# Retention weights loaded after x and scaled by GpSimd, with tile 0's attention moved into the first period

**Profiler page.** One profiled execution on the slowest core, in us unless ns is written; L12 is line 12 of the kernel. 1 busy time (PEld: TensorE's weight loads), 2 busy tenths in 40 slices (PEclk: granted clock), 3 DMA queues, 4 the chain that ended last, 5 costly groups with the idle time before them and its releaser, 6 DMA issues.

```text
span 793.0 us, 16803 instructions; the slowest of 8 cores (785.8 to 793.0 us)
## 1 busy us (share of the span) xinstructions
PE 684.6 (86%) x6048; PEld 573.8 (72%) x6048; DVE 656.0 (83%) x937; ACT 545.8 (69%) x1083; POOL 44.5 (6%) x83
## 2 busy tenths in 40 slices
PE   0375577999999999999999999999999999999840
PEld 0254254888888888888888888888888888888720
DVE  1796753879999898989898989898989898987865
ACT  0126223769696969787878787878787888878641
POOL 5000000000101010101010101010101010100000
PEclk9978886999999999999999999999999999999955
DMA  8999940003131414141313141314131313121111
GB/s 156 315 288 263 329 144 36 2 1 121 55 121 54 120 55 120 55 120 55 121 54 121 55 121 55 121 54 121 54 111 63 82 67 89 60 107 55 54 53 53
DMA packets 13279, 80.83 MB, mean 102 GB/s; under 512 B 2064, under 2 KB 2064, under 8 KB 4112
## 3 DMA queue, kind: packets, MB, share of 16 engines
q1 hardware_dynamic: 12480, 75.06, 28.6%
q0 software_dynamic: 720, 4.72, 3.7%
HBM read 67.68 MB, written 16.81 MB: 107 GB/s over the span
## 4 chain that ended last, share of the span: by engine, by line
PE 78%; DMA 7%; DVE 6%; ACT 4%; issue 4%; ACTq 0%; DVEq 0%; SPq 0%
PE pb L850 22%; PE pb L880 14%; PE pb L826 13%; PE pb L838 12%; PE pb L883 9%; DMA xr<-x_n 6%; PE pb L860 6%; DVE bnst L564 2%; PE pb L868 2%; DMA Gb<-x_n 1%; ACT h L437 1%; ACT h L424 1%; PE pb L805 1%; DVE Vs L690 0%; ACT h L431 0%
## 5 line engine op out<-in xcount | busy, mean ns | idle before, releaser
L850 PE MATMUL pb<-h,w2b 128*128 128x256 bf16 x1536 | 183.3, 279 | 14.9 <-ACT h L424 13.2
L850 PEld LDWEIGHTS pb<-h,w2b 128*128 128x128 bf16 x1536 | 151.6, 100 | 42.1 <-issue 22.0
L424 ACT ACTIVATE h<-pre,svec_s 128x256 bf16<-128x256 f32 x256 | 115.8, 522 | 43.8 <-DVE pre L669 41.7
L880 PE MATMUL pb<-svb,wtsb 128*128 128x256 bf16 x1024 | 134.5, 275 | 2.0 <-issue 1.8
L826 PE MATMUL pb<-xnb,w1b 128*128 128x256 bf16 x1024 | 126.4, 276 | 0.0
L880 PEld LDWEIGHTS pb<-svb,wtsb 128*128 128x128 bf16 x1024 | 99.6, 98 | 18.0 <-issue 5.9
L826 PEld LDWEIGHTS pb<-xnb,w1b 128*128 128x128 bf16 x1024 | 100.4, 98 | 16.2 <-issue 1.2
L431 ACT ACTIVATE h<-pb,svec_s 128x256 bf16<-128x256 f32 x192 | 78.7, 471 | 38.5 <-PE pb L850 36.6
L883 PE MATMUL pb<-xnb,diag 128*128 128x256 bf16 x640 | 91.9, 274 | 0.0
L838 PE MATMUL pb<-xnb,w1b 128*128 128x256 bf16 x512 | 87.5, 272 | 0.0
L621 DVE TENSOR_TENSOR_SCAN scanb<-a_s,carry,xn 128x256 f32<-128x256 f32 x128 | 83.9, 733 | 0.1
(11 more groups left out here) (108 smaller groups left out, 923.4 us busy)
## 6 DMA issues: line engine op xcount, KB each, us to landing
xn<-x_t SPq DMA_DIRECT2D x16, 1024.0 KB, 6.9
xr<-x_t SPq DMA_DIRECT2D x16, 1024.0 KB, 10.9
y_t<-xr SPq DMA_DIRECT2D x16, 1024.0 KB, 3.9
xr<-x_n SPq DMA_DIRECT2D x7, 1024.0 KB, 21.5
sret<-w_ret_t SPq DMA_DIRECT2D x4, 1024.0 KB, 32.7
MR<-scr_stats SPq DMA_DIRECT2D x14, 256.0 KB, 7.5
Zb<-x_n SPq DMA_DIRECT2D x3, 1024.0 KB, 17.8
Gb<-x_n SPq DMA_DIRECT2D x3, 1024.0 KB, 11.9
```

Source lines behind the costliest of these rows:

```text
L424: act.activation(out=h1[0][:, 2 * j + m, :], in_=pre[:, n % 4, m, :], func=AF.Gelu, bias=svec[:, SV_B1 + 2 * j + m:SV_B1 + 2 * j + m + 1]) ...
L850: i = pe.matmul(out=bank[:, m * TT:(m + 1) * TT], lhsT=w2b[:, cc, e * P:(e + 1) * P], rhs=h1[c == 0][:, cc, :], start=(cc == 0), stop=(cc ...
L880: pe.matmul(out=o, lhsT=wtsb[:, c, e * P:(e + 1) * P], rhs=svb[:, c, :], start=(c == 0), stop=False)
```

**Old kernel.**

| What | Value |
|---|---|
| median of 3 runs | 795.82 us (795.53 to 905.68) |
| profiled execution | 794.59 us; span of its slowest core 793.0 us |
| TensorE, DVE, ScalarE, GpSimd busy | 684.6, 656.0, 545.8, 44.5 us |
| shares of the chain that ended last | PE 78%, DMA 7%, DVE 6%, ACT 4% |
| DMA busy share by 40 slices | 8999940003131414... |

**Task.**

```python
xn = _layernorm(x, axis=-1)
s = retention(xn) @ W.T + b + depthwise_conv5(xn) + conv_b   # retention: s = a*s + (1-a)*x_t
gf = global_net(mean over time of xn)                        # 1024-512-256-1, gelu, sigmoid
out = xn
for _ in range(3):
    tf = coupling_net(out)                                   # 1024-1024-512-256-1, gelu, sigmoid
    coupling = 0.1 + adaptive_range * (0.7*gf + 0.3*tf - 0.5) * 2
    out = out + coupling * twist(out)                        # twist swaps quarters and signs
x = x + s * silu(out)
```

**Modification.**

- SyncE's order of loads: all sixteen ring loads, tile 1 of `xt`, then the four pieces of the retention weights. These go to four buffers, the last two of which are ring buffers (`Zb`, `Gb`) that come free late.
- The weights are scaled on GpSimd behind the first halo copy; DVE's `scale_w` is gone.
- `w1` is loaded when the second ring buffer has landed; `w2`, `w3` behind `w1`; the global net's weights behind the fifteenth tile.
- `normalise(1)` on DVE moves behind the last statistics and the global net's input, and `scan(0)` ahead of `w1n`.
- Tile 0's attention runs in the first period: four heads ahead of layer 2, the others between the small layers.
- At the end of each period, each small layer of tile k+1 comes ahead of the same layer of tile k. Banks are placed to suit.

```diff
@@ sync
             def w_load(i):
-                if i >= 2:
-                    sync.wait_ge(s_wc, i - 1)
-                sync.dma_start(out=sv_[i % 2][:], in_=wts_h[i]).then_inc(s_wst[i % 2], 16)
+                sync.dma_start(out=w_stage[i][:], in_=wts_h[i]).then_inc(s_wst[i], 16)
...
             ring_load(0)
+            ring_load(1)
             x_load(0)
-            ring_load(1)
-            ring_load(2)
+            for i in range(2, NT):
+                ring_load(i)
             x_load(1)
-            ring_load(3)
-            ring_load(4)
             w_load(0)
             w_load(1)
-            for i in range(5, 10):
-                ring_load(i)
+            sync.wait_ge(s_z, 13)
             w_load(2)
-            ring_load(10)
-            ring_load(11)
+            sync.wait_ge(s_z, 14)
             w_load(3)
-            for i in range(12, NT):
-                ring_load(i)
@@ gpsimd
-            pool.dma_start(out=w1b[:], in_=w1_h).then_inc(s_w1, 16)
...
+            pool.wait_ge(s_rl[1], 16)
+            pool.dma_start(out=w1b[:], in_=w1_h).then_inc(s_w1, 16)
...
-            pool.wait_ge(s_r, 2)
+            pool.wait_ge(s_w1, 16)
             pool.dma_start(out=w2b[:], in_=w2_h).then_inc(s_w2, 16)
             pool.dma_start(out=w3b[:], in_=w3_h).then_inc(s_w3, 16)
-            halo(0)
-            pool.wait_ge(s_r, 4)
+            pool.wait_ge(s_rl[14 % 5], 16 * (14 // 5 + 1))
             pool.dma_start(out=gw1b, in_=g1_h).then_inc(s_g1, 16)
             pool.dma_start(out=gw2b[:], in_=g2_h).then_inc(s_g2, 16)
+            halo(0)
+            pool.wait_ge(s_set, 1)
+            for i in range(4):
+                pool.wait_ge(s_wst[i], 16)
+                for b in range(2):
+                    c = 2 * i + b
+                    w = pool.tensor_scalar(out=wtsb[:, c, :], in0=bl(w_stage[i])[:, b, :],
+                                           scalar1=oma[:, c:c + 1], scalar2=None, op0=ALU.mult)
+                w.then_inc(s_wc, 1)
@@ vector
             normalise(0)
+            stats(2)
+            inverse(2)
+            scan(0)
             dve.wait_ge(s_w1, 16)
             dve.tensor_scalar(out=w1n[:], in0=w1b[:, 2:6, :], scalar1=-1.0, scalar2=None,
                               op0=ALU.mult).then_inc(s_w1n, 1)
-            stats(2)
-            inverse(2)
-            normalise(1)
-            scan(0)
...
             dve.tensor_scalar(out=gcvb[:], in0=pb[4][:, 0:8], scalar1=pb[4][:, 8:9], scalar2=float(1.0 / T),
                               op0=ALU.subtract, op1=ALU.mult).then_inc(s_gd, 1)
+            normalise(1)
+            turn(1)
@@ tensor
-            attention(0, 6)
-            attention(0, 7)
-
+            pe.wait_ge(s_wc, 4)
+            pe.wait_ge(s_diag, 1)
             for k in range(NT):
...
+                cut = [0, 4, 6, 7] if k == 0 else [0, 6, 7, 8]
+                for e in range(cut[0], cut[1]):
+                    attention(k, e)
                 layer2(k, 1)
...
+                if k + 1 < NT:
+                    layer2(k + 1, 0)
                 layer2(k, 2)
```

More of the change, by code:

```diff
@@ L74, in build_nc @@
     place(("mr", 0), 4)
-    place(("mr", 1), 5)
+    place(("mr", 1), 7)
     for j in range(4):
@@ L82, in build_nc @@
     place(("l4", 0, 0), 5)
-    for d in range(4):
-        place(("a", 0, d), d)
     place("gz", 4)
@@ L87, in build_nc @@
     place("g2", 6)
-    place("g3", 7)
+    place("g3", 4)
     for k in range(NT):
[L90 to L94, removed]
+        place(("a", k, 0), 0)
+        place(("a", k, 1), 1)
+        place(("a", k, 2), 5)
+        place(("a", k, 3), 6)
         place(("l2", k, 1, 0), 2)
@@ L102, in build_nc @@
                 place(("v", k + 1, j), 2 * j + 1)
-        place(("l2", k, 2, 0), 0)
-        place(("l2", k, 2, 1), 1)
         if k + 1 < NT:
-            place(("l2", k + 1, 0, 0), 2)
-            place(("l2", k + 1, 0, 1), 3)
-        place(("l3", k, 2), 4)
+            place(("l2", k + 1, 0, 0), 0)
+            place(("l2", k + 1, 0, 1), 1)
+        place(("l2", k, 2, 0), 2)
+        place(("l2", k, 2, 1), 3)
         if k + 1 < NT:
-            place(("l3", k + 1, 0), 5)
-        place(("l4", k, 2), 6)
+            place(("l3", k + 1, 0), 4)
+        place(("l3", k, 2), 5)
         if k + 1 < NT:
-            place(("l4", k + 1, 0), 7)
+            place(("l4", k + 1, 0), 6)
+        place(("l4", k, 2), 7)
     with ExitStack() as ctx:
@@ L179, in build_nc @@
         ring = [xr[0], xr[1], Zb, Gb, xn[2]]
+        w_stage = [sv_[0], sv_[1], Zb, Gb]
         z_sb = scanb[:, 0, :]
@@ L198, in build_nc @@
         s_g2 = sem("s_g2")
-        s_wst = [sem(f"s_wst{i}") for i in range(2)]
+        s_wst = [sem(f"s_wst{i}") for i in range(4)]
         s_rl = [sem(f"s_rl{i}") for i in range(5)]
@@ L465, in _ @@
             root(2)
+            root(3)
             for j in range(4):
@@ L469, in _ @@
                 if j == 1:
-                    root(3)
-            root(4)
-            cast_x(1)
+                    root(4)
+            root(5)
             cast_scan(0)
+            root(6)
             gelu2(0, 0, 0)
@@ L477, in _ @@
             tanh_k(0, 0)
-            for g in range(5, 8):
+            for g in range(7, 10):
                 root(g)
[L480 to L484, removed]
             act.activation(out=gch2b[:, 0:1], in_=svec[:, SV_GB2:SV_GB2 + 1], func=AF.Gelu)
@@ L498, in _ @@
                            bias=half_b[:, 1:2]).then_inc(s_ga, 1)
-            evict(0, 3)
             for k in range(NT):
-                gelu_pre(k, 1, 0)
-                if k >= 1:
+                if k == 0:
+                    for j in range(4):
+                        gelu_pre(k, 1, j)
                     evict(k, 0)
-                gelu_pre(k, 1, 1)
-                if k >= 1:
                     evict(k, 1)
-                gelu_pre(k, 1, 2)
-                gelu_pre(k, 1, 3)
-                if k >= 1:
+                    cast_x(k + 1)
+                    gelu2(k, 1, 0)
+                    gelu2(k, 1, 1)
+                    evict(k, 2)
+                    gelu3(k, 1)
+                    tanh_k(k, 1)
+                    evict(k, 3)
+                else:
+                    gelu_pre(k, 1, 0)
+                    evict(k, 0)
+                    gelu_pre(k, 1, 1)
+                    evict(k, 1)
+                    gelu_pre(k, 1, 2)
+                    gelu_pre(k, 1, 3)
                     evict(k, 2)
@@ L513, in _ @@
                         cast_x(k + 1)
[L514 to L517, removed]
+                    gelu2(k, 1, 0)
+                    gelu2(k, 1, 1)
+                    gelu3(k, 1)
                     evict(k, 3)
-                tanh_k(k, 1)
+                    tanh_k(k, 1)
                 if k >= 1:
@@ L529, in _ @@
                     cast_scan(k + 1)
+                    gelu2(k + 1, 0, 0)
+                    gelu2(k + 1, 0, 1)
                 gelu2(k, 2, 0)
@@ L532, in _ @@
                 if k + 1 < NT:
-                    gelu2(k + 1, 0, 0)
-                    gelu2(k + 1, 0, 1)
+                    gelu3(k + 1, 0)
                 gelu3(k, 2)
                 if k + 1 < NT:
-                    gelu3(k + 1, 0)
+                    tanh_k(k + 1, 0)
                 tanh_k(k, 2)
-                if k + 1 < NT:
-                    tanh_k(k + 1, 0)
             tanh_out(NT - 1)
@@ L602, in normalise @@
                 if k < 2:
-                    dve.wait_ge(s_full[4 + k], slot[("mr", k)][1] + 1)
-                    mr4 = pb[4 + k][:].rearrange("p (b s q) -> p b s q", b=2, s=2)
+                    dve.wait_ge(s_full[slot[("mr", k)][0]], slot[("mr", k)][1] + 1)
+                    mr4 = pb[slot[("mr", k)][0]][:].rearrange("p (b s q) -> p b s q", b=2, s=2)
                 else:
@@ L615, in scan @@
             def scan(k):
-                dve.wait_ge(s_xn, max(k + 1, 2))
+                dve.wait_ge(s_xn, k + 1)
+                if k == 0:
+                    dve.wait_ge(s_full[slot[("mr", 1)][0]], slot[("mr", 1)][1] + 1)
                 if k >= 1:
@@ L626, in scan @@
                 dve.tensor_copy(out=carry[:], in_=scanb[:, :, TT - 1]).then_inc(s_car, 1)
[L628 to L634, removed]
             n_kd = [0]
@@ L741, in _ @@
                               op0=ALU.mult).then_inc(s_w1n, 1)
-            stats(2)
-            inverse(2)
-            normalise(1)
-            scan(0)
[L746 to L759, removed]
+            for g in range(3, 10):
                 stats(g)
                 inverse(g)
-            turn(1)
+                if g == 5:
+                    turn(0)
             dve.wait_ge(s_r, len(GROUPS))
@@ L893, in _ @@
             z_sum(2)
+            z_sum(3)
             pe.wait_ge(s_w1, 16)
@@ L896, in _ @@
             pe.wait_ge(s_cast, 1)
[L897 to L906, removed]
+            for j in range(2):
+                u_net(0, j)
+                v_net(0, j)
+            z_sum(4)
+            z_sum(5)
```

(34 more changed lines are left out.)

**Effect.** The kernel now needs 1.4% more time.

The changed kernel took 807.33 us (median; 806.47 to 880.84) against 795.67 us before (795.09 to 905.68): a ratio of 1.0144, 95% interval 1.0125 to 1.0162. The highest number on either side is an execution in which one die ran at a lower clock; the ratios, and the differences of times from here on, leave such executions out, and the two medians are then 806.73 and 795.53 us. The kernel became 11.2 us slower where 9 us of gain was forecast. The profiled execution took 807.93 us, the span of its slowest core is 806.4 us.

What follows compares the result with a forecast made beforehand. Loads bind until the last x, and TensorE sets the pace from about 160 us; tile 1's attention beginning 9 us earlier was subtracted from 795.8 and written as 786.5 us, range 776 to 796.

Steps and rivals of the forecast that it cites:

- the price of a scaling on GpSimd: Scaling the retention weights: 1 to 1.3 us per 1,024 elements on GpSimd, about 9 us for the eight.
- the place of attention: Tile 0's attention, ahead of cycle 1's second layer, needs all scaled weights; it was to start near 111 us.
- the unfavourable case: Strongest way to no gain: GpSimd scales at 2.3 ns per element, eight take 18.7 us, attention starts at 121, end 796.
- x was to be summed near 87 us instead of 99: Load phase: sums of x for the global net ready near 87 us instead of 99.
- taking 4.2 MB from in front of the last tile of x: Loads: retention weights put behind x; 4.2 MB at 0.32 MB per us takes about 13 us from before the last x.
- The start of the scaling: GpSimd begins to scale after tile 0's halo copy, which waits for normalising of tile 1: some 102 us.
- the end of the weights' loads: Load phase: loads of the retention weights still end at about 105 us, since the bytes are the same.
- next to nothing to win: From about 160 us, TensorE is busy 41.16 of 42 us, so the small layers' new order gains next to nothing.
- TensorE would wait for the weights: First attention, moved ahead of cycle 1's second layer, must wait for all scaled weights, until near 111 us.
- a low clock: First tile with attention: 2 to 3 us extra at TensorE's low clock, 0.70 in 120 to 140 us.
- The work of a tile with attention: A whole tile of TensorE work with attention: about 39 us, from 587 us over 15 tiles.
- the moment at which tile 1's attention begins: Tile 1's attention, at 161.37 us before, was to begin near 152 us, 9 us earlier.

**Why the prediction was wrong.**

- **What failed: the price of a scaling on GpSimd, and with it the place of attention.** The prediction put one scaling of 128x1024 at 1 to 1.3 us, so that the eight would take 9 us and attention would start near 111 us. One takes 2.84 us alone; the eight ran from 112.9 to 136.9 us, 24 us instead of 9, and TensorE waited 26.1 us for them, in a stretch in which it ran nothing else, since attention stands ahead of layer 2 in its order. This is the main cause of the slowdown: with the scaling given back to DVE in the very same place, and all else as changed, the kernel took 789.26 us instead of 806.73, 17.5 us less. No row gave 1 to 1.3 us. The nearest row that the prediction had, 292 ns for 128 elements in an affine select, would have given 2.3 us per scaling; it was used only for the unfavourable case, and that case was still short of the 2.8 us measured. In the kernel before, with nothing changed but that GpSimd scaled in place of DVE, mostly under the loads, the time rose by only 1.2 us: the slow engine costs much only where nothing hides it.
- The Trainium skill, page "GPSIMD Engine Reference", section "Engine selection", calls one-input elementwise work on GpSimd roughly line-rate. These traces do not agree, if DVE's pace is the measure: 2837 ns for the scaling against 748 ns on DVE, 3.8 times as long.
- **Also failed: x was to be summed near 87 us instead of 99.** The 99 us was the landing of the fourteenth tile; in the kernel before two more tiles followed, and the sums were ready at 111.35 us. And taking 4.2 MB from in front of the last tile of x was counted as 13 us, as if bytes alone set the pace of x. The sums ended at 105.4 us, 6.0 us earlier. SyncE, which issues the loads, spent most of the load phase waiting for TensorE to free a buffer of the ring, in both kernels. SyncE's longest entry in the view of waits up to 140 us, for the kernel before (us in total, times, longest):

```profile
SPq L282 <- PE pb L805: 77.3, 10, 18.6
```

and for the changed kernel:

```profile
SPq L280 <- PE pb L791: 75.0, 11, 22.3
```

In the kernel before, the retention weights filled the DMA in the meantime (its share is 0.97 over the first 100 us); without them the share fell to 0.79 and 0.74 from 60 us on. The last tile's load was issued at 85.86 us, when the sum that used its buffer ended, 10.1 us earlier than before (95.92 us). But it took 13.6 us instead of 8.9, with the global net's weights and the retention weights in the queues beside it, so that it landed only 5.3 us earlier.
- **The start of the scaling and the end of the weights' loads were placed too early.** GpSimd was to begin near 102 us, after the halo copy; it began at 112.9, since normalising tile 1 follows the sums. The weights were to be loaded by about 105 us; the last piece was issued at 90.04 us and took 27.0, to 117.0. So even with DVE's fast scaling in this place, where the last piece landed at 115.6 us, TensorE waited 8.0 us for the weights and attention started at 117.7 us, not 111.
- **Also failed: "next to nothing to win" in the order of the small layers.** A busy share of 41.16 of 42 us hid 0.3 us per period. In the kernel before, that order alone gave 789.51 us, 6.5 us less: about 4 us over 14 periods (40.88 to 40.59 us each) and about 2 us behind the last evenly spaced store (99.8 us from there to the end of the span before, 97.5 with the order).
- **What was right.** That TensorE would wait for the weights, and that the first heads pay for a low clock (1.87 us for a group of eight matmuls instead of 0.87). The work of a tile with attention was put at 39 us and 2 to 3 more; it took 42.6 (137.41 to 179.98).
- **The sum.** The prediction took the time from the moment at which tile 1's attention begins, behind which TensorE sets the pace. (161.37 - 152 is 9.4 us; it stands there as 9, and 795.8 - 9 would be 786.8, not 786.5.) That attention began at 179.98 us instead of 152, 28.0 us late, and the new order gave back 6.5: 786.5 + 28.0 - 6.5 = 808.0, close to the 806.73 measured. Against the kernel before, the slowdown of 11.2 us is +17.5 us for GpSimd's scaling in the exposed place and -6.5 us for the new order; what is left for the rest of the change, that is the loads, normalising and attention moved, is 0.2 us. The same shows directly: the changed kernel with the scaling on DVE took 789.26 us, the kernel before with the new order alone 789.51. So 789.26 us is near the forecast of 786.5 for another reason than the one forecast. The traces show where the gain of the earlier sums went: attention left a stretch in which TensorE had gaps for one in which it has none. With the scaling on DVE, the first period began at 117.69 us, 5.1 us earlier than the first gelu of that period in the kernel before (122.83 us), but with all eight heads in it it took 42.8 us (to 160.51) instead of 38.5 (to 161.37).
- Left open: which of the moved pieces in the load phase helps and which hurts, and how much of the pace of x the ring sets; no run changed these one by one.

**What to carry to other kernels.**

Before work is handed to an idle engine, take its time per element from a row of that engine with a like operation, and ask what will run meanwhile: 23 us of GpSimd's scaling under the loads cost 1.2 us, and 24 us behind them cost 17.5. A load queue that is always busy need not be limited by bytes alone: look at what the issuing engine waits for, and at what will share the queues with the last load. And in an engine that is 98% busy, the order of two independent pieces that end a period is still worth a look, by putting first the one whose inputs are ready first.

**What the runs showed of the hardware that was not expected.**

- A DVE copy of 128x4 elements that takes 0.17 us lasted 9.40 us when GpSimd ran 40 selects back to back beside it, and ended 0.4 us before them (14.91 + 9.40 = 24.31 us; the selects ran to 24.75). With the selects moved ahead of it, it took 0.17 us again. The same holds on all eight cores: 8.3 to 9.5 us beside the selects, 0.17 to 0.25 us with the selects moved. The Trainium skill, page "SBUF — State Buffer", section "Who interferes with whom", says that such a copy can need ports shared with GpSimd, and that the second to issue is blocked until the first instruction ends. The trace agrees on the blocking; which of the two issued first it doesn't settle (the records begin at 14.91 and 14.94 us). One select took about 0.25 us (9.81 / 40), so here DVE stayed blocked through nearly all of the train. That isn't so every time: in the changed kernel with the scaling on DVE, the copy got through after 4.7 and 4.6 us on two of the cores, halfway through the train, and in the kernel before, DVE's casts of 128x128 beside the same selects took 0.32 to 0.39 us instead of 0.22.
- While GpSimd scaled, DVE's work beside it was held far less: its first coupling took 1.04 us instead of 0.41, one addition 1.52 us instead of 0.69, and the others kept their times.
